# Six more feed-forward tiles woven into the gathers of a graph layer, with six turns a tile

**Profiler page.** How to read it: one execution, slowest core, us unless ns; L and a number is a source line. 1 busy time by engine, 2 the same in 40 slices (tenths; PEclk the granted TensorE clock), 3 DMA queues, 4 the chain that set the end, 5 groups by cost and what they waited for, 6 DMA issues and landing times. The chain is left out here.

```text
span 3365.7 us, 49752 instructions
## 1 busy us (share of the span) xinstructions
PE 2853.5 (85%) x11444; PEld 1830.2 (54%) x11445; DVE 2233.7 (66%) x3560; ACT 608.2 (18%) x1075; POOL 2292.9 (68%) x2884
## 2 busy tenths in 40 slices
PE   4869999989788939978888888888887686799898
PEld 1438888745477727753333333333332584587687
DVE  9945555476566537766777777777776568566566
ACT  1013333201111113420000000000000343233233
POOL 0077777688888747747777777777777783565565
PEclk8979999999989969999999999999999556899999
DMA  2314444456566454437777777777778673576464
GB/s 101 131 53 153 153 153 151 154 199 216 188 217 211 161 207 134 130 117 213 218 217 222 220 213 220 222 215 218 219 214 184 214 253 100 174 258 230 161 196 145
DMA packets 283765, 618.95 MB, mean 184 GB/s; under 512 B 57671, under 2 KB 62800, under 8 KB 283625
## 3 DMA queue, kind: packets, MB, share of 16 engines
q0 software_dynamic: 120416, 316.67, 31.7%
q1 hardware_dynamic: 135656, 249.51, 21.8%
q10 hardware_dynamic: 27552, 51.39, 4.2%
HBM read 461.65 MB, written 161.39 MB: 185 GB/s over the span
## 5 line engine op out<-in xcount | busy, mean ns | idle before, releaser
L212 POOL DMA_INDIRECT rec_d<-rec,to x782 | 884.9, 1132 | 229.4 <-issue 227.3
L1626 PE MATMUL PA<-gathered,onehot 128*128 128x512 f32 x1668 | 853.3, 626 | 157.5 <-DMA gathered<-y_d,from 128.8
L1597 POOL DMA_INDIRECT gathered<-y_d,from x834 | 800.8, 960 | 234.3 <-issue 202.8
L1712 DVE TENSOR_TENSOR agg<-agg,PA 128x512 f32 x834 | 571.6, 685 | 255.5 <-PE PA L1626 194.7
L1626 PEld LDWEIGHTS PA<-gathered,onehot 128*128 128x128 f32 x1668 | 273.9, 190 | 673.3 <-DVE agg L1712 375.2
L2426 DVE TENSOR_TENSOR ZLm<-PTZm,ZHm 128x512 fp32r<-128x512 f32 x112 | 77.4, 691 | 151.5 <-ACT ZHm L2404 151.5
L1699 DVE TENSOR_TENSOR onehot<-PC,row_f 128x768 f32<-128x768 f32 x139 | 132.2, 951 | 50.2 <-PE PA L1626 39.9
L2359 PE MATMUL PHm<-e_hi,ZHm 128*128 x448 | 137.8, 307 | 5.1 <-DVE ZLm L2426 4.2
L2323 POOL DMA_INDIRECT ZX<-zx_d,from_m x112 | 109.6, 978 | 28.4 <-issue 19.9
L2359 PE MATMUL PHm<-e_hi,ZLm 128*128 x448 | 126.4, 282 | 0.0
L2359 PE MATMUL PHm<-e_lo,ZHm 128*128 x448 | 126.3, 282 | 0.0
(11 more groups left out here) (448 smaller groups left out, 6769.2 us busy)
## 6 DMA issues: line engine op xcount, KB each, us to landing
Qc<-q_d SPq DMA_DIRECT2D x14, 1792.0 KB, 17.0
Kc<-k_d SPq DMA_DIRECT2D x14, 1792.0 KB, 10.3
gathered<-y_d,from POOLq DMA_INDIRECT x834, 3.7
xn_d<-XN SPq DMA_DIRECT2D x49, 256.0 KB, 3.0
q_d<-Q SPq DMA_DIRECT2D x49, 256.0 KB, 2.0
k_d<-K SPq DMA_DIRECT2D x49, 256.0 KB
v_d<-V SPq DMA_DIRECT2D x49, 256.0 KB, 2.0
XNc<-xn_d ACTq DMA_DIRECT2D x49, 256.0 KB, 6.1
```

What stands on the lines that cost most here:

```text
L212: e.indirect_dma_start(dest, bass.IndirectOffsetOnAxis(to[s][0:rows, j:j + 1], 0), rec[s][0:rows, 2 * j:2 * j + 2], None).then_inc(scat.se ...
L1597: e.indirect_dma_start(gathered[s][j][:, :], None, y_d, bass.IndirectOffsetOnAxis(from8[s][:, j:j + 1], 0))\
L1626: e.matmul(PA[j][:, :], onehot[s][:, j, :], gathered[s][j][:, :], start=True, stop=True)\
L1712: e.tensor_tensor(rows, rows, PA[j][:, :], ALU.add).then_inc(f_add.sem, 1)
```

**Timings so far.**

- median of 3 runs: 3375.29 us (3372.77 to 3378.03)
- the profiled execution's own time: 3367.38 us
- its span in the profile: 3365.7 us
- busy in the span: TensorE 2853.5, VectorE 2233.7, GpSimd 2292.9, ScalarE 608.2 us
- front stage, first scatter to last `mixed`: 1194 to 1503 us
- gather stage, first pace instruction to last: 1514 to 2598 us
- TensorE's clock granted over the span: 0.928

**Task.**

```python
xn = layernorm(x)
agg = segment_sum(xn[src], dst)                    # 100000 rows gathered and added by node
gnn = relu(xn @ self_w.T + self_b + agg @ neigh_w.T + neigh_b)
y   = xn + flow_attention(layernorm(xn)*g1 + be1)  # 8 heads, one matrix once its sums are known
h   = layernorm(y) * g2 + be2
mix = y + gelu(h @ W1 + b1) @ W2 + b2              # 512 -> 256 -> 512
x   = x + gnn + mix
x   = x + top2_of_8_experts(layernorm(x))
```

**Change tried.** Of the 49 feed-forward tiles 23 instead of 17 are woven into the gathers, and 26 instead of 32 are made in the front stage. A woven tile takes six turns instead of eight; 23 x 6 = 138 of the 139 turns are used, 17 x 8 = 136 before. In the front stage the root of a tile comes eight scatter turns behind instead of two (SCAT_LAST - FRONT). In a woven tile the query transposes stand behind the third matmul of the first turn, the attention products behind its sixth; y_of and y_statistics follow in the next turn, sum_up and normal share a turn, low_q shares one with the tile before's mixed.

```diff
-        FUSED = 17
+        FUSED = 23
         FRONT = TILES - FUSED
-        STEPS = 8
-        assert FRONT == SCAT_LAST - 2 and FUSED * STEPS < ETILES // GRP
+        STEPS = 6
+        EARLY_TURNS = SCAT_LAST - FRONT
+        assert EARLY_TURNS > 0 and EARLY_TURNS % 2 == 0 and FUSED * STEPS < ETILES // GRP
...
-                stages(e, SCAT_LAST, (0, scatter), (-2, root_of_front))
+                stages(e, SCAT_LAST, (0, scatter), (-EARLY_TURNS, root_of_front))
...
                 def tile(m):
                     for k in range(STEPS):
-                        if k == 4:
+                        if k == 3:
                             root(m)
                         gather(m * STEPS + k, k % 2)
...
-                def spread(t, s):
+                def spread(t, s, halfway=None):
                     e.wait_ge(f_hot.sem, f_hot.after(t))
                     for j in range(GRP):
+                        if halfway and j == GRP // 2:
+                            halfway()
...
                 def tile(m):
-                    steps = (turn_q, attention, None, None, turn_u, first_products, turn_hidden, second_products)
-                    for k in range(STEPS):
-                        spread(m * STEPS + k, k % 2)
-                        if steps[k]:
-                            steps[k](m)
+                    spread(m * STEPS, 0, lambda: turn_q(m))
+                    attention(m)
+                    spread(m * STEPS + 1, 1)
+                    spread(m * STEPS + 2, 0)
+                    turn_u(m)
+                    spread(m * STEPS + 3, 1)
+                    first_products(m)
+                    spread(m * STEPS + 4, 0)
+                    turn_hidden(m)
+                    spread(m * STEPS + 5, 1)
+                    second_products(m)
...
                 def first_half(m):
-                    turn(m * STEPS + 1, 1, lambda: low_q(m))
-                    turn(m * STEPS + 2, 0, lambda: y_of(m), lambda: y_statistics(m))
-                    turn(m * STEPS + 3, 1, lambda: sum_up(m))
-                    turn(m * STEPS + 4, 0, lambda: normal(m))
-                    turn(m * STEPS + 5, 1, lambda: low_u(m))
+                    turn(m * STEPS + 1, 1, lambda: y_of(m), lambda: y_statistics(m))
+                    turn(m * STEPS + 2, 0, lambda: sum_up(m), lambda: normal(m))
+                    turn(m * STEPS + 3, 1, lambda: low_u(m))
 
                 def tile(m):
                     first_half(m)
-                    turn(m * STEPS + 6, 0, lambda: bias(m), lambda: scaled_q(m + 1))
-                    turn(m * STEPS + 7, 1, lambda: low_hidden(m), lambda: xn_with_bias(m + 1))
-                    turn(m * STEPS + 8, 0, lambda: mixed(m))
+                    turn(m * STEPS + 4, 0, lambda: bias(m), lambda: scaled_q(m + 1))
+                    turn(m * STEPS + 5, 1, lambda: low_hidden(m), lambda: xn_with_bias(m + 1))
+                    turn(m * STEPS + 6, 0, lambda: mixed(m), lambda: low_q(m + 1))
```

More of the change, by code:

```diff
@@ L1806, in _ @@
                 xn_with_bias(0)
-                turn(0, 0)
+                turn(0, 0, None, lambda: low_q(0))
                 with e.Fori(0, FUSED - 1, 1) as m:
@@ L1811, in _ @@
                 first_half(last)
[L1812 to L1815, removed]
+                turn(last * STEPS + 4, 0, lambda: bias(last))
+                turn(last * STEPS + 5, 1, lambda: low_hidden(last))
+                turn(last * STEPS + 6, 0, lambda: mixed(last), ahead=last * STEPS + 7 < turns)
+                for t in range(last * STEPS + 7, turns):
                     turn(t, t % 2, ahead=t + 1 < turns)
```

**Outcome.** The kernel now needs 0.62% less time.

| | before | changed |
|---|---|---|
| median of 4 runs each, same chip | 3374.03 us (3372.13 to 3378.03) | 3352.49 us (3349.14 to 3357.17) |
| ratio | 1 | 0.9938, 95% interval 0.9926 to 0.9949 |
| the profiled execution | 3367.38 us, span 3365.7 | 3352.47 us, span 3350.8 |
| first scatter to last add of the front stage | 308.2 us | 260.0 us |
| first pace instruction to last | 1083.9 us | 1120.6 us |

The changed kernel is faster by 21.5 us in the medians and by 14.9 us in the two profiled executions, where 15.5 had been forecast. The sum came out; several of its terms did not, as the experiments show.

What follows compares the result with a forecast made beforehand. GpSimd was taken to set the gather stage's beat at 7.6 us a turn, and a front tile to cost 8.0 us. Terms -48 + 2 + 5 + 4 + 21.5 = -15.5 us gave 3360 us, range 3336 to 3394.

Steps and rivals of the forecast that it cites:

- Front stage, -48 and +2: Stage before the gathers: six tiles fewer at 8.0 us each, 48 us less; extra scatter turns before the first root, +2.
- the late start: Front stage: six extra scatter turns ahead of the first root delay the stage by 2 us, bounds 0 and 5.
- Six roots, +5: Gather stage: six more roots on GpSimd at 0.83 us each cost 5.0 us in full.
- Slower gathers, +4: Gather stage: gathers in the turn behind a root run slower, 4 us for six more tiles, bounds 0 and 4.
- The new wait, +21.5: Fourth gather of 21 tiles following a jump: GpSimd waits for VectorE's indices, 29.4 us, less 7.9 us of old waits.
- the step that gave 1.4 us a tile: Gather stage, VectorE followed through one tile: indices ready at +25.0 us, GpSimd wants them at +23.6.
- the old waits of 7.9 us: Gather stage before the change: the pace instruction's waits for VectorE's indices, claimed to go with the old order.
- VectorE's jump outruns GpSimd: Rival, gather stage: a longer pause at VectorE's loop jump cancels the gain, up to +18 us, 3393 us; chance 0.24.
- The pause goes: Rival, VectorE's loop in the gather stage: the shorter loop no longer pauses at jumps, -45 us, 3330 us; chance 0.12.
- TensorE fills the gather stage: Rival: TensorE's work for six more tiles does not fit between gathers, +7 us at most, 3375 to 3382; chance 0.15.

**Why the prediction was right, and where it was not.**

**Front stage, -48 and +2.** Measured -48.1 in all. The price of 8.0 us a tile held, and so did the time of the first root: it starts 51.5 us behind the first scatter, forecast 51.3. Of the bounds 0 and 5 for the late start 0 was right, and the 2 that was taken was too much: seven of the eight scatter turns took 5.6 us and one 6.8, which makes the 5.7 in the mean that the forecast reckoned with anyway.

**Six roots, +5.** The roots are all there: with the loop written out the fourth turn is 8.42 us where others are 7.59, so six more are +5.0.

**Slower gathers, +4.** This term had the wrong cause and the wrong sign. The page's group now has a mean of 951 ns instead of 960, and 834 x 9 ns are -7.5 us:

```profile
L1598 POOL DMA_INDIRECT gathered<-y_d,from x834 | 793.4, 951 | 234.0 <-issue 219.6
```

What makes a gather slow is not the root ahead of it but VectorE's step beside it. Of the 26 gathers over 1.05 us in the kernel before, 12 start while VectorE runs sum_up (L1759), as in the first pair of rows (tile 11 before), and 8 while it runs normal (L1764). Each of the 12 ends 1.50 us behind the start of that sum_up, however early it began. In the changed kernel 4 gathers are over 1.05 us: the wait has moved the gather's start 0.55 us ahead of sum_up (L1768) in 22 of 23 tiles, as in the second pair, and there it takes 0.94 us.

```profile
2234.99 1.41 POOL L1597 DMA_INDIRECT gathered<-y_d,from  x1 [0.30 <-issue]
2234.90 0.68 DVE L1759 TENSOR_TENSOR records<-records,qsum 128x512 f32<-128x512 f32 x1
```

```profile
1785.10 0.94 POOL L1598 DMA_INDIRECT gathered<-y_d,from  x1 [0.30 <-PE PA L1629]
1785.65 0.69 DVE L1768 TENSOR_TENSOR records<-records,qsum 128x512 f32<-128x512 f32 x1
```

With the loop moved by 64 the wait is gone and the meeting is back in 19 of 23 tiles; written out, 4 gathers are slow by it. That is most of why the stage takes 1083.2 us moved by 64 and 1075.5 us written out. What the two engines contend for, no run here shows.

**The new wait, +21.5.** This is the term that was mis-sized. Mechanism, place and number of times were right: the fourth gather, 21 tiles, VectorE's indices late by the pause and by the turn of y_of. But the step that gave 1.4 us a tile measured 2.2 (10.63 - 8.42), and it fails in three places, which the tile above shows, with zero at 1757.62. The copy of indices came at +13.1, earlier than the +13.55 forecast. Then the pause was 3.93 us in the mean, not 3.35. Then the longest turn, from its one-hot to the end of its copy, took 8.55 us (1774.81 to 1783.36), where 7.9 had been read the earlier trace rows from a kernel in which it did not follow a jump. So the indices were there at +25.7, not at +25.0. That the pace instruction alone waits 27.5 us, as foretold (about 29), is luck: the forecast overlooked that the root ahead of it needs statistics made in that same late turn. The root takes up the first part of the delay, 16.4 us in all and more where the pause is longer, and leaves the pace about the same 1.45 us in each tile, since VectorE always needs the same time from the statistics to the indices. The fourth turns tell the whole: the 23 of them take 46.6 us more than 23 x 8.42. Less the old waits of 7.9 us, that is +38.7 us.

**The sum.** Measured in spans: -48.1 + 5.0 - 7.5 + 38.7 - 3.5 elsewhere = -15.4, and 0.5 in other turns makes -14.9. The -3.5, against 0 forecast, lies behind the last gather: from the last pace to the end are 767.3 us before and 763.0 now, but 762.7 to 767.0 in the other kernels, the kernel before with its loop written out (764.3) among them, so it is not the change. That the sum met the forecast within 1 us is luck. A wait 17 us larger than forecast was made up by gathers 11.5 us better than forecast, in part because that very wait took them out of VectorE's way, by the late start that did not come, and by the 3.5 us at the end.

**The rivals.** "VectorE's jump outruns GpSimd" came closer than the result tells. It put the break-even at a wait of 2.1 us a tile, and the wait was 2.2; the time stayed faster only because the costs beside it were smaller. Moved by 16 or 112 instructions the same program shows this rival: no gain at all. "The pause goes" was forecast at -45 us; with the loop moved by 32 to 96 the ratios of 0.9844 to 0.9861 are 47 to 52 us below the kernel before. It was given 0.12, and it hung on where the loop happens to start. "TensorE fills the gather stage" is out: with the loop written out the tiles take 46.4 us, GpSimd's own beat.

The prediction weighed a rule of the Trainium skill, "Runtime: NRT & Kernel Launch", section "Instruction fetch mechanics": a taken branch to code outside what is held forces a fetch. The runs agree with that. They disagree with its blocks of 256 instructions with two held: the trace fetches 128 at a time, and a loop that pauses at 0 and at 128 but not at 64 fits pieces of 128. Four such pieces are as much in all as the two blocks of the page.

**What to carry to other kernels.**

A step that is nearly free in a stage with slack stays free only as long as every hand-over in that stage has slack: before packing more work in, follow each wait of the engine that sets the beat, the small ones too (here the root's as well as the gather's), through the longest turn, and look at what a shift in time puts side by side (here gathers and VectorE's sum_up). A jump of a loop is such a hand-over: price its pause at the place where it will stand, not where it stands now. If a pause at a jump decides, write the loop out, or make it short enough and place it so that it is not fetched again; the version written out was the best run here, 1.8% below the kernel before.

**What was not expected of the hardware.**

A loop of 315 instructions pauses 3.9 us at each jump or not at all, by where it starts in the code: 64 instructions put ahead of it were worth 35 to 38 us in the changed kernel (3314.30 us, against 3349.47 unmoved and 3352.71 moved by 128). Why the pause is 3.35 us in the kernel before, and 3.7 to 3.9 with the changed loop, stayed open: a fetch under way at the jump was the guess, but with two tiles a jump the last fetch is long done by then and the pause is 3.82.

TensorE's clock falls around the new wait. Busy time of the tile above in stretches of 4 us, and TensorE's first row behind its idle time (the transposes of the normalised tile, turn_u):

```profile
1781.00:1785.00 4.00, 3.10 (x6) 0.97 (x6) 2.91 (x5) 0.00 (x0) 1.96 (x4) 1.00 0.33 120
1785.00:1789.00 4.00, 0.59 (x3) 0.59 (x4) 3.70 (x6) 0.00 (x0) 2.98 (x4) 0.86 0.70 219
1789.00:1793.00 4.00, 4.00 (x10) 2.01 (x9) 3.04 (x7) 0.60 (x1) 3.21 (x5) 0.72 0.73 229
```

```profile
1788.41 1.11 PE L1646 MATMUL PM<-ident,ksum 128*128 128x128 f32 x4 [3.55 <-DVE ksum L1773]
```

TensorE waited 3.55 us for VectorE's normal (L1773), a step of the turn behind the late one; the gathers of the fourth turn, which it needs next, were late too, issued from 1783.79 on. TensorE was busy 0.59 of 4 us, and the granted clock fell to 0.86 and 0.72 of full, that is to its lower level (1.2 GHz) for part of those 8 us, and back to 1.00 at 1793. Over three tiles the mean is 0.95 in the changed kernel and 1.00 with the loop written out. The turns behind it are 7.6 us either way, so here it cost nothing that shows.
